# Q/K features ordered feature by head, score stacks moved in fewer and wider DRAM transfers, evicted keys and queries in two tiles

**Trace summary.** How to read it: one execution, slowest core, us unless ns; L and a number is a source line. 1 busy time by engine, 2 the same in 40 slices (tenths; PEclk the granted TensorE clock), 3 DMA queues, 4 the chain that set the end, 5 groups by cost and what they waited for, 6 DMA issues and landing times. The chain is left out here.

```text
span 809.7 us, 14978 instructions; the slowest of 8 cores (796.0 to 809.7 us)
## 1 busy us (share of the span) xinstructions
PE 693.7 (86%) x5440; PEld 601.9 (74%) x5440; DVE 490.9 (61%) x1267; ACT 423.3 (52%) x858; POOL 95.6 (12%) x141
## 2 busy tenths in 40 slices
PE   0768799886886889999999996889799999798997
PEld 0756678775775677888888896768578888687786
DVE  4345585775674556877777564475566555676563
ACT  3336566442554646555555462255566365466573
POOL 4210200131030000000000001021011112210020
PEclk9988799988998959999999998669999999999799
DMA  6588765667766041344442103886700557978300
GB/s 173 178 167 166 159 117 113 164 137 151 144 141 120 2 143 58 108 121 122 122 123 100 53 1 103 193 167 132 157 2 2 138 115 153 168 138 185 73 1 23
DMA packets 87144, 93.82 MB, mean 116 GB/s; under 512 B 56488, under 2 KB 81440, under 8 KB 83616
## 3 DMA queue, kind: packets, MB, share of 16 engines
q1 hardware_dynamic: 86096, 91.87, 48.8%
q10 hardware_dynamic: 976, 1.00, 0.4%
HBM read 72.50 MB, written 20.35 MB: 115 GB/s over the span
## 5 line engine op out<-in xcount | busy, mean ns | idle before, releaser
L1452 PE MATMUL psum<-kS,qS 128*112 128x376 f32 (+1 forms) x384 | 120.5, 390 | 46.2 <-DMA qS<-q_scratch 21.8
L1452 PEld LDWEIGHTS psum<-kS,qS 128*112 128x112 f32 x384 | 64.6, 199 | 69.5 <-DMA qS<-q_scratch 23.8
L1478 PE MATMUL psum<-qS,kS 128*125 128x224 f32 (+1 forms) x448 | 97.7, 324 | 9.3 <-ACT qS L1100 3.1
L1478 PEld LDWEIGHTS psum<-qS,kS 128*125 128x125 f32 (+1 forms) x448 | 80.1, 213 | 22.4 <-issue 5.5
L1224 DVE TENSOR_REDUCE L2mx<-psum 112x1 f32<-112x375 f32 x128 | 66.5, 544 | 46.7 <-PE psum L1452 45.5
L1087 ACT ACTIVATE L0P<-psum 125x448 f32<-125x448 f32 (+1 forms) x112 | 58.2, 543 | 42.8 <-PE psum L1484 27.4
L1087 ACT ACTIVATE L2P<-psum 125x448 f32<-125x448 f32 (+1 forms) x112 | 57.6, 543 | 38.9 <-PE psum L1478 30.7
L1645 ACT ACTIVATE MOEhH<-MOEhf 128x448 fp32r<-128x448 f32 x72 | 41.1, 573 | 57.0 <-PE psum L199 55.2
L1220 DVE CUSTOM_DVE_ANT_0 L0junk<-psum,L0mb 112x112 f32<-112x112 f32 (+1 forms) x128 | 47.1, 407 | 33.9 <-PE psum L1452 33.3
L1771 DVE TENSOR_TENSOR MOEhL<-MOEhf,MOEhH 128x448 fp32r<-128x448 f32 x72 | 44.3, 620 | 35.9 <-ACT MOEhH L1645 35.0
L1224 DVE TENSOR_REDUCE L0mx<-psum 112x1 f32<-112x375 f32 x64 | 33.3, 543 | 29.6 <-PE psum L1452 29.3
(11 more groups left out here) (304 smaller groups left out, 1896.5 us busy)
## 6 DMA issues: line engine op xcount, KB each, us to landing
k_scratch<-w2Hodd SPq DMA_DIRECT2D x64, 188.0 KB
kS<-k_scratch SPq DMA_DIRECT2D x32, 376.0 KB, 7.2
w1f<-ffn_w_dram SPq DMA_DIRECT2D x9, 1024.0 KB, 8.3
w2f<-ffn_w_dram SPq DMA_DIRECT2D x9, 1024.0 KB, 5.5
qS<-q_scratch SPq DMA_DIRECT2D x48, 168.0 KB, 3.7
kS<-k_scratch SPq DMA_DIRECT2D x32, 188.0 KB, 8.0
attn_w<-attn_w_dram SPq DMA_DIRECT2D x5, 1024.0 KB, 6.7
ctx<-ctxT_dram SPq DMA_DIRECT2D x12, 375.0 KB
```

The costliest lines, as they stand in the source:

```text
L1452: ins = pe.matmul(PS[0:S, 2 + k % 2, n * y.KP:(n + 1) * y.KP], qS[:, un.par, h // 2, h % 2, :], kS[:, un.par, h // 2, 0:y.KP], start=n == ...
L1478: ins = pe.matmul(PS[0:y.KS, k % 2, 2 * S * n:2 * S * (n + 1)], kS[:, un.par, j, kt * y.KS:(kt + 1) * y.KS], qS[:, un.par, j, :, :], start ...
```

**Starting point.**

| | before |
|---|---|
| median of 3 runs | 809.81 us (809.28 to 810.69) |
| span of the profiled execution | 809.7 us (core 0; the cores from 796.0 to 809.7) |
| TensorE matmul busy | 693.7 us, 86% |
| VectorE / ScalarE busy | 490.9 us, 61% / 423.3 us, 52% |
| DMA | 87144 packets, 93.82 MB, mean 116 GB/s; 56488 packets under 512 B |
| mean granted TensorE clock, core 0 | 0.919 |

**Reference program.**

```python
q, k, v = x_norm @ Wq + bq, src @ Wk + bk, src @ Wv + bv   # src: x_norm, or the context
s = (q[head] @ k[head].T) * 16 ** -0.5                      # 16 heads, each [112, 112 or 375]
p = softmax(mask(s))
x = x + concat_heads(p @ v[head]) @ Wo + bo
```

**Patch.** The columns of the Q and K weights (and their biases) are permuted on the host, so that partition 8 r + j of chunk c holds feature r of head 8 c + j. The scratch tensors take the layout of the stacks: per parity 128 rows x 8 pairs of heads x width for the keys, and 2 x 64 rows x 8 x 112 for the queries. The two heads of a pair are now j and j + 8.

- Write: three transfers of 128 partitions x 2 chunks in place of four of 128 partitions x 1 chunk; the part that the stack holds twice is written twice.
- Read: the key stack in one transfer of all 128 partitions, in place of two of 32 and two of 16 partitions; the query stack in two of 64 partitions, in place of two of 48 and two of 16.
- The 16 selecting rows of each half of kS were set once by ScalarE at the start; now they lie in the key scratch, are written there at the start by four transfers from DRAM to DRAM, and are read back with every key stack.
- kHL and qHL exist once for each parity; an eviction waits for the write of the unit two before.
- The product with the values picks the head by the new pairing, and the normalisation (VectorE) puts the heads back in order.

```diff
-        m["kHL"] = m["wide"]["w2"][0][:, :, :].rearrange("p a b -> p (a b)")[:, 0:2 * C * SCP]\
-            .rearrange("p (n c s) -> p n c s", n=2, c=C)
+        m["kHL"] = [tile[:, :, :].rearrange("p a b -> p (a b)")[:, 0:2 * C * SCP]
+                    .rearrange("p (n c s) -> p n c s", n=2, c=C) for tile in m["wide"]["w2"]]
...
             for par in range(2):
-                for c in range(C):
-                    sp.dma_start(t["q_scratch"][par, 8 * c:8 * c + 8, 0], zeros[:, :]).then_inc(sg["q_zeroed"], 16)
+                for b in range(2):
+                    sp.dma_start(t["q_scratch"][par, b, 0:16].rearrange("r j s -> (r j) s"), zeros[:, :])\
+                        .then_inc(sg["q_zeroed"], 16)
             sp.wait_ge(*sg.at("q_zeroed", 0))
+            sp.wait_ge(*sg.at("k_masked", 0))
...
-            act.dma_start(pairmask[:, :], t["pairmask"]).then_inc(sg["pair_in"], 16)
...
-            act.wait_ge(*sg.at("pair_in", 0))
-            act.activation(m["kS"][:, 0, :, :], pairmask[:, :].unsqueeze(2).broadcast_to([128, H // 2, SCP]),
-                           ACT.Identity).then_inc(sg["kept_rows"], 1)
+            for par in range(2):
+
+                for b in range(2):
+                    act.dma_start(t["k_scratch"][par, 64 * b:64 * b + 16].rearrange("p j s -> p (j s)"), t["kmask"][b])\
+                        .then_inc(sg["k_masked"], 16)
...
-        qHL = sb("qHL", [128, 2, C, S], F32R)
+        qHLs = sb("qHL", [128, 2, 2, C, S], F32R)
...
-                    for part in range(2):
-                        for c in range(C):
-                            sp.dma_start(scratch[8 * c:8 * c + 8, part, :, 0:width],
-                                         kept[:, part, c, 0:width].bitcast(F32))\
-                              .then_inc(sg[f"{what}_kept{un.par}"], 16)
+                    for a, part in enumerate(parts):
+                        sp.dma_start(rows[:, a + 1, :, :, 0:width].rearrange("c r j s -> (r j) c s"),
+                                     kept[:, part, :, 0:width].bitcast(F32))\
+                          .then_inc(sg[f"{what}_kept{un.par}"], 16)
...
-                    for b in range(2):
-                        heads = t["k_scratch"][un.par, b::2, :, :, 0:y.KP]
-                        sp.dma_start(kS[64 * b + 32:64 * b + 64, un.par, :, 0:y.KP].bitcast(F32),
-                                     heads.rearrange("j a r s -> (a r) j s")).then_inc(sg[f"k_stacked{un.par}"], 16)
-                        sp.dma_start(kS[64 * b + 16:64 * b + 32, un.par, :, 0:y.KP].bitcast(F32),
-                                     heads[:, 0].rearrange("j r s -> r j s")).then_inc(sg[f"k_stacked{un.par}"], 16)
+                    sp.dma_start(kS[:, un.par, :, 0:y.KP].bitcast(F32), t["k_scratch"][un.par, :, :, 0:y.KP])\
+                      .then_inc(sg[f"k_stacked{un.par}"], 16)
...
                     for b in range(2):
-                        heads = t["q_scratch"][un.par, b::2]
-                        sp.dma_start(qS[64 * b:64 * b + 48, un.par, :, b, :].bitcast(F32),
-                                     heads.rearrange("j a r s -> (a r) j s")).then_inc(sg[f"q_stacked{un.par}"], 16)
-                        sp.dma_start(qS[64 * b + 48:64 * b + 64, un.par, :, b, :].bitcast(F32),
-                                     heads[:, 1].rearrange("j r s -> r j s")).then_inc(sg[f"q_stacked{un.par}"], 16)
+                        sp.dma_start(qS[64 * b:64 * b + 64, un.par, :, b, :].bitcast(F32), t["q_scratch"][un.par, b])\
+                          .then_inc(sg[f"q_stacked{un.par}"], 16)
...
-                    if prev:
-                        act.wait_ge(*sg.after(f"q_kept{prev.par}", prev))
+                    if before:
+                        act.wait_ge(*sg.after(f"q_kept{un.par}", before))
...
-                    dve.tensor_tensor(on[:, :].rearrange("p (h d) -> p h d", h=H), sums[:, :, 0:HD],
-                                      rden[:, :].unsqueeze(2).broadcast_to([S, H, HD]), ALU.mult)\
+                    dve.tensor_tensor(on[:, :].rearrange("p (b j d) -> p j b d", b=2, j=H // 2),
+                                      sums.rearrange("p (j b) c -> p j b c", b=2)[:, :, :, 0:HD],
+                                      rden[:, :].rearrange("p (j b) -> p j b", b=2).unsqueeze(3)
+                                      .broadcast_to([S, H // 2, 2, HD]), ALU.mult)\
                        .then_inc(sg["o_norm"], 1)
...
+                            head = H // 2 * (h % 2) + (8 * i + h) // 2
                             ins = pe.matmul(PS[32 * j:32 * j + 32, b, e * S:(e + 1) * S],
-                                            vA[0:y.KS, un.par, kt, 8 * i + h, :], P[0:y.KS, i, kt, h, :],
+                                            vA[0:y.KS, un.par, kt, head, :], P[0:y.KS, i, kt, h, :],
```

More of the change, by code:

```diff
@@ L360, in prepare @@
         zeros = sb("zeros", [128, S])
-        pairmask = sb("pairmask", [128, H // 2])
         sg.phase(power_set=1, quart_set=1, w_in0=16, w_in1=16, w_in2=16, w_in3=16, const_in=16 * 4, late_in=16 * 2, x_in=16,
@@ L364, in prepare @@
                  geps_set=4, below=4, ternary=4, q_gain=1, c_hi=1, c_lo=1, zeros_set=1,
-                 q_zeroed=16 * 2 * C, kept_rows=2, pair_in=16, ctx_in0=16, ctx_in1=16, stack_zero=1, pads=2, nm_zero=1,
+                 q_zeroed=16 * 4, k_masked=16 * 4, ctx_in0=16, ctx_in1=16, stack_zero=1, pads=2, nm_zero=1,
                  masks_cast=3)
@@ L412, in _ @@
                            scale=QK_SCALE).then_inc(sg["quart_set"], 1)
-            act.activation(m["kS"][:, 1, :, :], pairmask[:, :].unsqueeze(2).broadcast_to([128, H // 2, SCP]),
-                           ACT.Identity).then_inc(sg["kept_rows"], 1)
         @block.gpsimd
@@ L697, in raised_by @@
              av_psum=4, av_sb=2, t1_psum=1, rden=1, o_norm=1, ot_psum=1, ot_sb=1, ot_lo=1, o_psum=1)
-    for name in ("k_kept", "k_stacked", "q_kept", "q_stacked"):
-        n[f"{name}{un.par}"] = 64
+    for name, copies in (("k_kept", 3), ("k_stacked", 1), ("q_kept", 3), ("q_stacked", 2)):
+        n[f"{name}{un.par}"] = 16 * copies
     if un.first_of_layer:
@@ L792, in sb @@
             return stk.enter_context(nc.sbuf_tensor(group[0].name + nm, shape, dt))
-        wh, wl, kHL, bvB = m["wh"], m["wl"], m["kHL"], m["bvB"]
+        wh, wl, bvB = m["wh"], m["wl"], m["bvB"]
         ctxT = m["ctx"][:, :, 0:C * SC].rearrange("p n (c s) -> p n c s", c=C)
         cH, cL = m["cH"], m["cL"]
-        qHL = sb("qHL", [128, 2, C, S], F32R)
+        qHLs = sb("qHL", [128, 2, 2, C, S], F32R)
         kS, qS, nmx = m["kS"], m["qS"], m["nmx"]
@@ L912, in _ @@
                 elif st in ("KD", "QD"):
-                    what, scratch, kept, width = (("k", t["k_scratch"][un.par], kHL, y.KP) if st == "KD" else
-                                                  ("q", t["q_scratch"][un.par, :, 1:], qHL, S))
+                    rows = t["k_scratch"][un.par].rearrange("(b a r) j s -> b a r j s", b=2, a=4)\
+                        if st == "KD" else t["q_scratch"][un.par].rearrange("b (a r) j s -> b a r j s", a=4)
+                    what, kept, width, parts = (("k", m["kHL"][un.par], y.KP, (0, 0, 1)) if st == "KD" else
+                                                ("q", qHLs[:, un.par], S, (0, 1, 0)))
                     sp.wait_ge(*sg.after(what + "_lo", un))
@@ L991, in _ @@
             for st, k, un in order_of(group, "act"):
-                y, prev = un.layer, un.back(1)
+                y, prev, before = un.layer, un.back(1), un.back(2)
+                kHL, qHL = m["kHL"][un.par], qHLs[:, un.par]
                 if st == "W" and y.ffn:
@@ L1050, in _ @@
                     act.wait_ge(*sg.after("k_psum", un, k + 1))
-                    if prev:
-                        act.wait_ge(*sg.after(f"k_kept{prev.par}", prev))
+                    if before:
+                        act.wait_ge(*sg.after(f"k_kept{un.par}", before))
                     if y.ternary:
@@ L1246, in _ @@
                     dve.wait_ge(*sg.after("q_sum", un))
-                    if prev:
-                        dve.wait_ge(*sg.after(f"q_kept{prev.par}", prev))
+                    if before:
+                        dve.wait_ge(*sg.after(f"q_kept{un.par}", before))
                     dve.tensor_copy(qHL[:, 0, :, :], qf[:, :, :]).then_inc(sg["q_hi"], 1)
@@ L1676, in _ @@
                 act.wait_ge(*sg.after("k_psum", un, c + 1))
-                act.activation(m["kHL"][:, 0, c, :], PS[:, K_BANK[c], 0:SCP], ACT.Identity,
+                act.activation(m["kHL"][0][:, 0, c, :], PS[:, K_BANK[c], 0:SCP], ACT.Identity,
                                bias=after.bias_col(m, "bk", c)).then_inc(sg["k_sb"], 1)
@@ L1834, in _ @@
                 dve.wait_ge(*sg.after("k_sb", un, c + 1))
-                high, low_part = (m["kHL"][:, part, c, :] for part in range(2))
+                high, low_part = (m["kHL"][0][:, part, c, :] for part in range(2))
```

(10 more changed lines are left out.)

**Estimate beforehand.** The prediction took TensorE's 27.2 us of waits for stacks before the scores as the bound on the gain. Its terms, 10 + 3 - 3 - 4 = 6 us gained, gave 804 us, range 794 to 816 us.

**After the run.** Run time went down by 4.3%.

The changed kernel takes 776.5 us against 810.3 us, each the median of four executions. One execution on each side (815.9 and 847.2 us) was in a slower state (in the first the cores of one die had a granted clock of 0.82 to 0.86), and such executions are left out of the ratios and the comparisons. The three others took 770.6, 773.0 and 780.0 us against 809.3, 809.8 and 810.7 us: ratio 0.957, 95% interval 0.952 to 0.962.

What follows compares the result with a forecast made beforehand.

Steps and rivals of the forecast that it cites:

- the bound on the gain: TensorE's idle time before the scores: 21.8 us behind query stacks and 5.4 us behind one key stack, 27.2 us in all.
- A net of 1 us from each wait for a stack: TensorE's ten waits before the scores: about 3.0 us less issuing against 2.7 us for added bytes; 10 us gained.
- the price of the bytes: Stack transfers of a cross unit: 488 KB more, at 184 GB/s with DMA engines 0.90 busy, takes 2.7 us.
- The key read in runs of 12 KB instead of 1.5 KB gives part of the time back: Key stack read: longer runs should return part of the 2.7 us for added bytes; no separate size given.
- 3 us from the second tile, which frees the eviction of ScalarE: ScalarE's single early 8.8 us wait for a write goes with a second tile; 3 us gained.
- 3 us lost at the start, for the selecting rows copied in DRAM: Start of the kernel: 752 KB of selecting rows copied beside the weight loads; 3 us lost.
- 4 us of new waits behind the larger writes: Cross units: the key write grows from 752 to 1128 KB; 4 us lost in new waits.
- The way to a slower kernel: 16 cross units: full DMA engines, about 1 us more each, start uncompensated; near 817 us; slower by over 0.2%: chance 0.28.

**Why the prediction was right in direction and wrong in size.**

**Main cause.** The gain comes from which partitions of SBUF the reads that build the stacks reach, and for a smaller part from the number of transfers. The kernel before read its stacks with transfers of 16, 32 and 48 neighbouring partitions; the changed one reads keys over all 128 and queries over 64. With the changed kernel's reads cut again into pieces of 32 neighbouring partitions (the narrow cut), 16 transfers per unit, all of the gain was gone (813.7 us, ratio 1.0035). With the same 16 transfers, the reads cut over heads, so that each key read covers all 128 partitions, it took 787.1 us (0.972). With 32 partitions per read again but every fourth one of the 128, it took 793.3 us (0.976). So reads that stay within 32 neighbouring partitions cost some 22 to 25 us; a 376 KB key read landed after 7.2 us there and after 5.2 us in both other cuts. In the three kernels the main queue moved the same 108.78 MB, and its packets kept the DMA engines busy for 409 us in the narrow cut against 366 and 371 us in the others. The seven transfers more per unit (16 in place of 9) cost some 12 us (ratio 0.972 against 0.957). Where the rows lie in DRAM differs between these cuts as well, but the kernel before gathered its reads of 32 neighbouring partitions from all over the key scratch, and its 376 KB reads landed after 7.2 us too. No kernel here changes the place in DRAM alone.

By the Trainium skill, "SBUF — State Buffer", section "Door 1: The DMA port swizzle", partitions 0 to 31 lie behind 8 of 16 DMA ports, 0 to 63 behind the same 8, and all 128 behind all 16. By that rule a key read of 32 neighbouring partitions reaches 8 ports and one of every fourth partition all 16, while a query read stays at 8 in all three cuts. The runs agree: the key reads got faster in both other cuts, the query reads, which never leave their 64 partitions, did not (landing after 3.5 us in the narrow cut, 3.6 us with every second partition, 3.8 us over heads).

**What bounds the kernel, and the bound on the gain.** The prediction took the waits of TensorE for query and key stacks before the scores as the bound, 27.2 us. The place was right, the bound was too low. The trace had another 10.5 us of idle time at the same line under "issue", where the profile shows nothing that was waited for; it moved with the transfers (1.8 us in the changed kernel, 14.6 with the narrow reads, 5.8 with the cut over heads). The whole, 37.7 us, fell to 8.6. Between the two profiled executions the span fell by 41.1 us, from 809.7 to 768.6. Against the 29.1 us of these waits stands a start 5.6 us longer. Beside them TensorE's busy time fell by 20.8 us for the same 5440 matmuls (693.7 to 672.9): the mean granted clock of the slowest core was 0.948 instead of 0.919 (0.938 to 0.952 over the eight cores instead of 0.914 to 0.928), and one matmul for the scores took 368 ns instead of 390 in the mean. The clock stands at the upper of its two levels, 2.4 GHz, for more of the run, with less idle time before the work. The terms overlap and are no exact sum, but this one was missing in the prediction.

**A net of 1 us from each wait for a stack.** This is the step that failed. The prediction set 3.0 us less of issuing against 2.7 us for more bytes and took 10 us from ten waits; these waits fell by 20.4 us (27.2 to 6.8), and with "issue" by 29.1. The term that was wrong is the price of the bytes. The prediction priced them at 184 GB/s, the rate of a stage of the kernel before in which the DMA engines were 0.90 busy. That was the rate of narrow transfers, not of full engines: from 34 to 60 us the changed kernel moved 249 GB/s at 0.92, where the kernel before had 171 at 0.80, and the main queue's packets took 369 us for 108.8 MB against 395 us for 91.9 MB. The added bytes were more than paid for by the width of the transfers. The prediction did not speak of their partitions at all, although the diff widened the reads from 16, 32 and 48 to 64 and 128.

**The key read in runs of 12 KB instead of 1.5 KB gives part of the time back.** Not seen. With the runs cut from 12 KB to 1504 bytes by padding the scratch, the kernel took 776.6 us (ratio 0.958), as the changed kernel did (0.957).

**3 us from the second tile, which frees the eviction of ScalarE.** Not there. With one tile for the evicted keys and queries the changed kernel took 772.2 us (0.949), and the kernel before with two tiles alone 809.6 and 811.8 us beside 811.4. ScalarE's 8.8 us wait for the query write was real (43.0 to 51.8 us), but inside it TensorE stood 5.4 us for a key stack, which the tile does not touch.

**3 us lost at the start, for the selecting rows copied in DRAM.** Right in kind, 5.6 us in size: the first statistics of x began at 21.3 us instead of 15.6, and x landed 17.2 us after its issue instead of 10.9. That the copied rows alone do this was not tried.

**4 us of new waits behind the larger writes.** None appeared: no engine but SyncE waits for a write of the scratch in the trace of the changed kernel, and the waits of the SyncE queue for these writes went from 36.6 to 32.4 us.

**The way to a slower kernel**, 817 us, assumed the DMA engines to be full; they were busy, not full.

Left open: how the gain divides between key and query reads, and what the wider writes add. Open too is how the seven transfers more cost some 12 us: with the cut over heads the waits before the scores were only 2.4 us longer than in the changed kernel, and TensorE's busy time was 15.8 us higher at a lower clock (0.908 on the slowest core against 0.948). By the Trainium skill, "DMA: Bandwidth & Descriptors", section "Why a DMA increments its semaphore by 16 and not by 1", a transfer is spread over the largest number of engines, up to 16, that divides the slowest dimension of both of its sides. That would put the old writes of 8 heads on 8 engines; no run here shows it.

**What to carry to other kernels.**

Before a transfer is priced by its bytes, look at which partitions it reaches: two transfers of the same size and runs landed here after 5.2 and 7.2 us, by whether their 32 partitions lay apart or were neighbours. A high DMA share says that the engines are occupied, not that they move what they can; put the GB/s beside it and compare stages of the same kernel. A layout that writes some data twice to get one transfer over all 128 partitions can win although it moves 19% more bytes.

**What the runs showed of the hardware that was not expected.**

- Nearly the same DMA share carried very different rates: 0.69 with 146 GB/s before and 0.70 with 198 GB/s after over the first attention layers. In the stage from 34 to 60 us it was 0.80 with 171 and 0.92 with 249.
- Cutting a read of 1504 KB into 1024 runs of 1504 bytes instead of 128 of 12 KB cost 0.7 us of landing time (8.8 against 8.1) and nothing in the kernel's time (ratios 0.958 and 0.957 to the kernel before).
- A read of 376 KB took 7.2 us to land over 32 neighbouring partitions and 5.2 us over 32 spread ones, the same as over 128.
